# Row sums of attention in quarters: a head's columns dealt to two groups of 32 rows, inverses spread by small transfers

## The diff under test

For every half but the last (z < 15) a sum is four matmuls with 32 columns of ones instead of two with 64. A head's blocks of 32 queries are dealt in turn to two groups of 32 rows, so the sums of 512 queries lie in 256 columns of `ps[2][:, 1]`. `turn` transposes 256 columns, `invert` yields 8 inverses a row in `rz_part`, and SyncE issues eight SBUF-to-SBUF transfers of 32 rows x 32 bytes that put both groups' inverses into `rzT` in all rows of the head. `turn_back` waits for these. It is moved: for odd z from i = 1 to i = 2, for even z from i = 4 to i = 5, and `rotate(p + 1, 3)` now stands ahead of `normalise`. The last half keeps the old form.

```diff
--- before.py
+++ after.py
@@ -52,6 +52,8 @@
 ACC = (range(KB), range(KB, 2 * KB + 1))
 NA = sum(len(steps) - 1 for steps in ACC)
 NG = NS // 2
+KR = HALF // BT // 2
+QUARTER_COPIES = [(h, a, to) for h in range(2) for a in range(2) for to in range(2)]
 UNIT_AT = {0: 0, 1: 1, 3: 2, 5: 3}
 SUMS_BEFORE = {2: ["acc0"], 5: ["acc1", 9]}
 SUMS_AFTER = {1: ["first"]}
@@ -89,6 +91,16 @@
     qt, kb = STEPS[s]
     q0 = max(0, kb * P - qt * HALF)
     return q0, HALF - q0
+
+
+def in_quarters(z):
+
+    return z < 2 * NP - 1
+
+
+def turned(z):
+
+    return 16 * len(QUARTER_COPIES) * z if in_quarters(z - 1) else 16 * len(QUARTER_COPIES) * (z - 1) + 1
 
 
 def summed(p, k):
@@ -183,6 +195,7 @@
 
         qw = sb("qw", [P, NP, 2, 3, P], F32R)
         bb = sb("bb", [P, NP, D])
+        rz_part = sb("rz_part", [P, KR])
         rzT = sb("rzT", [P, HALF // BT])
 
 
@@ -230,7 +243,8 @@
         scores_done, exp_done, clip_done = sem("scores_done"), sem("exp_done"), sem("clip_done")
         pv_done, acc_done, sum_done = sem("pv_done"), sem("acc_done"), sem("sum_done")
         o_taken, o_done = sem("o_taken"), sem("o_done")
-        zT_ready, rzT_ready, rzb_ready = sem("zT_ready"), sem("rzT_ready"), sem("rzb_ready")
+        zT_ready, rz_part_ready, rzT_ready, rzb_ready = (
+            sem("zT_ready"), sem("rz_part_ready"), sem("rzT_ready"), sem("rzb_ready"))
         proj_o, x_attn = sem("proj_o"), sem("x_attn")
 
         block = ctx.enter_context(nc.Block())
@@ -283,6 +297,14 @@
             sp.dma_start(sin[:], sin_in).then_inc(tables, 16)
             sp.dma_start(cosf[:], cosf_in).then_inc(tables, 16)
             experts_loop(0)
+
+            for z in range(2 * NP - 1):
+                sp.wait_ge(rz_part_ready, z + 1)
+                if z > 0:
+                    sp.wait_ge(rzb_ready, z)
+                for h, a, to in QUARTER_COPIES:
+                    r, to = h * DL + a * BT, h * DL + to * BT
+                    sp.dma_start(rzT[to:to + BT, a * KR:(a + 1) * KR], rz_part[r:r + BT, :]).then_inc(rzT_ready, 16)
             sp.wait_ge(scores_done, NS * NP)
             experts(1)
             experts_loop(1)
@@ -598,13 +620,22 @@
                         pe.wait_ge(acc_done, NA * p + len(ACC[0]) - 1)
                     if k == "acc1":
                         pe.wait_ge(acc_done, NA * (p + 1))
+                    quarters = in_quarters(2 * p + (k not in ("first", "acc0")))
                     for h in range(2):
                         if k in ("acc0", "acc1"):
                             v = p_acc[:, h, q0:q0 + w]
                         else:
                             v = pr[:, (0 if k == "first" else NS * p + k) % NPB, h, 0:w]
-                        ins = nc.tensor.matmul(ps[2][h * DL:(h + 1) * DL, 1, q0:q0 + w], ones[:], v, start=first,
-                                               stop=last, skip_group_check=True)
+                        if quarters:
+                            v = v.rearrange("p (k a b) -> p a k b", a=2, b=BT)
+                            for a in range(2):
+                                r = h * DL + a * BT
+                                o = ps[2][r:r + BT, 1, q0 // 2:(q0 + w) // 2].rearrange("p (k b) -> p k b", b=BT)
+                                ins = nc.tensor.matmul(o, ones[:, 0:BT], v[:, a], start=first, stop=last,
+                                                       skip_group_check=True)
+                        else:
+                            ins = nc.tensor.matmul(ps[2][h * DL:(h + 1) * DL, 1, q0:q0 + w], ones[:], v, start=first,
+                                                   stop=last, skip_group_check=True)
                     ins.then_inc(sum_done, 1)
 
                 def turn_values(half):
@@ -1129,16 +1160,28 @@
 
                     p, qt = divmod(z, 2)
                     ve.wait_ge(sum_done, summed(p, "acc0" if qt == 0 else NS - 1))
-                    nc.vector.transpose(zT[:].rearrange("p a b -> p (a b)"), ps[2][:, 1, :]).then_inc(zT_ready, 1)
+                    w = HALF // 2 if in_quarters(z) else HALF
+                    nc.vector.transpose(zT[:].rearrange("p a b -> p (a b)")[:, 0:w], ps[2][:, 1, 0:w]
+                                        ).then_inc(zT_ready, 1)
 
                 def invert(z):
                     ve.wait_ge(zT_ready, z + 1)
-                    nc.vector.reciprocal(rzT[:], zT[:, :, 0]).then_inc(rzT_ready, 1)
+                    if in_quarters(z):
+                        if z > 0:
+                            ve.wait_ge(rzT_ready, turned(z))
+                        nc.vector.reciprocal(rz_part[:], zT[:, 0:KR, 0]).then_inc(rz_part_ready, 1)
+                    else:
+                        ve.wait_ge(rzT_ready, turned(z))
+                        nc.vector.reciprocal(rzT[:], zT[:, :, 0]).then_inc(rzT_ready, 1)
 
                 def turn_back(z):
-                    ve.wait_ge(rzT_ready, z + 1)
-                    nc.vector.transpose(rzb[:], rzT[:].unsqueeze(2).to_broadcast([P, HALF // BT, BT])
-                                        ).then_inc(rzb_ready, 1)
+                    ve.wait_ge(rzT_ready, turned(z + 1))
+                    if in_quarters(z):
+                        v = rzT[:].rearrange("p (a k) -> p k a", a=2).unsqueeze(3).to_broadcast([P, KR, 2, BT])
+                        o = rzb[:].rearrange("p (k a) b -> p k a b", a=2)
+                    else:
+                        v, o = rzT[:].unsqueeze(2).to_broadcast([P, HALF // BT, BT]), rzb[:]
+                    nc.vector.transpose(o, v).then_inc(rzb_ready, 1)
 
                 def normalise(z):
                     p, qt = divmod(z, 2)
@@ -1189,13 +1232,12 @@
                             invert(2 * p - 1)
                         if more:
                             rotate_add(p + 1, 1)
-                        if p > 0:
-                            turn_back(2 * p - 1)
                     if i == 2:
                         accumulate_rows(2 * k + 1)
                         if more:
                             rotate_low(p + 1, 0)
                         if p > 0:
+                            turn_back(2 * p - 1)
                             normalise(2 * p - 1)
                     if i == 3:
                         accumulate_rows(2 * k)
@@ -1208,13 +1250,14 @@
                         invert(2 * p)
                         if more:
                             rotate(p + 1, 2)
-                        turn_back(2 * p)
                     if i == 5:
                         if more:
                             rotate_add(p + 1, 2)
+                        turn_back(2 * p)
+                        if more:
+                            rotate(p + 1, 3)
                         normalise(2 * p)
                         if more:
-                            rotate(p + 1, 3)
                             rotate_add(p + 1, 3)
                             rotate_low(p + 1, 2)
                 turn(2 * NP - 1)
```

## What the kernel has to compute

```python
scores = jnp.clip(jnp.einsum('bhqd,bhkd->bhqk', q, k), -80.0, 80.0)
scores = jnp.where(causal[None, None], scores, -jnp.inf)
weights = jax.nn.softmax(scores / jnp.sqrt(jnp.float32(d_qk)), axis=-1)
attn = jnp.einsum('bhqk,bhkd->bhqd', weights, v)
```

## Where the time went without the edit

| What | Value |
|---|---|
| time, median of 3 runs | 527.33 us (527.18 to 528.33) |
| the profiled execution, its own time and its span | 529.77 us, 528.0 us |
| TensorE busy | 504.2 us, 95% of the span |
| VectorE busy | 439.8 us, 83% |
| ScalarE busy, GpSimd busy | 225.0 us (43%), 114.7 us (22%) |
| chain of waits, by engine | PE 90%, DVE 7%, DMA 1%, ACT 1% |
| attention stage from 180 to 360 us | TensorE busy throughout, granted clock 1.00, VectorE busy 17.36 to 19.77 us of every 20 |

### One profiled run, no edit

One profiled execution on the slowest core, in us unless ns is written; L12 is line 12 of the kernel. 1 busy time (PEld: TensorE's weight loads), 2 busy tenths in 40 slices (PEclk: granted clock), 3 DMA queues, 4 the chain that ended last, 5 costly groups with the idle time before them and its releaser, 6 DMA issues.

```text
span 528.0 us, 8318 instructions
## 1 busy us (share of the span) xinstructions
PE 504.2 (95%) x2938; PEld 386.5 (73%) x2938; DVE 439.8 (83%) x882; ACT 225.0 (43%) x355; POOL 114.7 (22%) x116
## 2 busy tenths in 40 slices
PE   5969999998989999999999999999999989999995
PEld 5758999997765665656566666666588778999995
DVE  6398998988878989989898989897934488899986
ACT  3443444444755343543435344534302453444441
POOL 5773433411321000000000000000151133335310
PEclk9888999999998999999999999999999998999999
DMA  7921111000000000000000000000220010211002
GB/s 251 418 99 41 40 47 53 1 0 2 1 1 0 1 2 1 1 0 1 1 1 1 0 2 1 1 0 1 81 79 1 0 41 20 61 40 40 0 1 80
DMA packets 9248, 18.67 MB, mean 35 GB/s; under 512 B 1280, under 2 KB 3328, under 8 KB 9088
## 3 DMA queue, kind: packets, MB, share of 16 engines
q1 hardware_dynamic: 8928, 18.22, 10.4%
q10 hardware_dynamic: 288, 0.02, 0.0%
HBM read 17.20 MB, written 1.05 MB: 35 GB/s over the span
## 4 chain that ended last, share of the span: by engine, by line
PE 90%; DVE 7%; DMA 1%; ACT 1%; SPq 1%; issue 0%; DVEq 0%; ACTq 0%
PE ps L241 21%; PE ps L242 19%; PE ps L243 19%; PE ps L584 13%; PE ps L695 5%; PE ps L606 5%; PE ps L551 3%; PE ps L554 1%; DVE x L982 1%; DVE m_lo L988 1%; DVE r_a L944 1%; DMA x<-in_x 1%; PE ps L409 1%; PE ps L485 1%; PE ps L521 1%; PE ps L443 1%
## 5 line engine op out<-in xcount | busy, mean ns | idle before, releaser
L823 ACT ACTIVATE pr<-ps 128x1024 f32<-128x1024 f32 (+1 forms) x96 | 77.4, 813 | 110.5 <-PE ps L243 109.8
L982 DVE SCALAR_TENSOR_TENSOR x<-ps,g_now,x 128x256 f32<-128x256 f32 x256 | 105.9, 475 | 18.6 <-PE ps L243 18.6
L314 POOL TENSOR_TENSOR w_hi<-w_raw,ones 128x512 fp32r<-128x512 f32 x36 | 38.0, 1055 | 319.8 <-DMA w_raw<-in_ffn 220.0
L241 PE MATMUL ps<-w_hi,m_hi 128*128 128x256 f32 x288 | 82.4, 286 | 10.3 <-DVE m_lo L988 10.3
L243 PE MATMUL ps<-w_hi,m_lo 128*128 128x256 f32 x288 | 82.3, 286 | 0.0
L242 PE MATMUL ps<-w_lo,m_hi 128*128 128x256 f32 x288 | 82.2, 286 | 0.0
L584 PE MATMUL ps<-pr,vv 128*64 128x512 f32 (+3 forms) x384 | 72.9, 501 | 0.0
L988 DVE TENSOR_TENSOR m_lo<-mm,m_hi 128x512 fp32r<-128x512 f32 x72 | 61.8, 858 | 10.4 <-ACT m_hi L749 9.5
L743 ACT ACTIVATE mm<-ps 128x512 f32<-128x512 f32 x72 | 43.1, 599 | 62.8 <-PE ps L243 56.7
L749 ACT CAST m_hi<-mm 128x512 fp32r<-128x512 f32 x72 | 44.8, 622 | 58.3 <-PE ps L243 58.1
L241 PEld LDWEIGHTS ps<-w_hi,m_hi 128*128 128x128 f32 x288 | 55.8, 194 | 14.8 <-DVE m_lo L988 5.9
(11 more groups left out here) (128 smaller groups left out, 875.4 us busy)
## 6 DMA issues: line engine op xcount, KB each, us to landing
w_raw<-in_ffn SPq DMA_DIRECT2D x36, 256.0 KB, 2.7
wo<-in_wo SPq DMA_DIRECT2D x1, 2048.0 KB, 12.9
x<-in_x SPq DMA_DIRECT2D x8, 128.0 KB, 2.7
out<-x SPq DMA_DIRECT2D x8, 128.0 KB, 1.8
uq<-in_uq SPq DMA_DIRECT2D x1, 512.0 KB, 5.9
uk<-in_uk SPq DMA_DIRECT2D x1, 512.0 KB, 6.7
qr<-in_qr SPq DMA_DIRECT2D x1, 512.0 KB, 7.5
qs<-in_qs SPq DMA_DIRECT2D x1, 512.0 KB, 8.1
```

The lines of the kernel that those rows point to most:

```text
L241: nc.tensor.matmul(o, ah, bh, start=start, stop=False, skip_group_check=True)
L823: nc.scalar.activation(pr[:, g % NPB, :, 0:w], ps[g % 2][:, :, 0:w], ACT.Exp, scale=SCALE).then_inc(exp_done, 1)
L982: nc.vector.scalar_tensor_tensor(out=x[:, t, :], in0=unit_out(half if j is None else m, b), scalar=0.5 if j is None else g_now[:, t, j:j + 1],
```

## A guess before measuring

The prediction took TensorE to set the attention stage's pace: 0.8 us saved on sums less 0.25 us for shape changes gives 0.55 us a pair, over some 7.3 of 8 pairs 4 us, hence 523.3 us, range 517 to 530.

## Measured

The edit cost 7.4% of the run time.

The changed kernel takes 567.38 us (median of 4 runs, 565.26 to 568.24) against 527.83 us of the kernel before beside it: ratio 1.074, 95% interval 1.071 to 1.078. It is slower by 39.6 us, far outside the forecast range. The profiled execution took 565.26 us with a span of 563.5 us.

What follows compares the result with a forecast made beforehand.

Steps and rivals of the forecast that it cites:

- the one on the transfers: Before turn_back: eight small transfers may make VectorE wait under 1 us, absorbed by its waiting for sums elsewhere in the pair.
- The size: Transfers before turn_back: a little over 3 us available, smallest nearby landing 1.8 us for 128 KB, VectorE's wait under 1 us.
- The absorption: In a head pair: VectorE's own waiting for the sums should absorb its wait of under 1 us for the transfers.
- That TensorE set the pace before: In the attention stage: TensorE's work makes up 90% of the chain of waits; VectorE and transfers matter only by holding it up.
- That four column groups overlap: Row sums on TensorE: if four groups overlap as two do now, streaming halves from 2.99 to 1.49 us a pair.
- The new sums: Quartered row sums on TensorE: 2.2 us a pair, with 0.35 us for five sums and 0.43 us for the widest.
- the changes of shape: Between sums and value products on TensorE: four added changes of matmul shape a pair, about 0.06 us each.
- The gain of a pair: Per head pair: 0.8 us saved on sums less 0.25 us for shape changes, so 0.55 us.
- the rate of one sum of 384 columns: Old row sums: 0.64 us for 384 columns, or 1.67 ns a column, prices a pair's 1792 columns at 2.99 us.
- The 26 us of the chain: Old row sums (L606) in the attention stage's chain of waits: 5% of the span, about 26 us.
- The strongest opposite case: Row sums: four groups don't stream beyond today's rate; shape changes and loads add 0.5 us a pair, 531 us; slower given 0.25.

## Afterwards

### Why the prediction was wrong

**The main cause.** The kernel takes 567.38 us, 39.6 us more than the kernel before, where 523.3 us in all had been forecast. It does so because VectorE, which runs its instructions in order, stands at `turn_back`, the transpose that needs the inverses, for 40.0 us in all: 0.56 to 5.31 us in 14 of the 15 quartered halves, until eight small transfers have landed that SyncE issues one after another. An issue takes 0.59 us, the last transfer is issued 4.35 us after the first, and its landing adds 1.7 us or more. With the transfers left out and the sums in quarters the kernel took 524.33 us; with the transfers and the old sums 569.43 us (one run); with half as many transfers of the same bytes 529.38 us.

**The step that failed** was the one on the transfers: eight small ones may make VectorE wait under 1 us, which its waiting elsewhere in the pair should absorb. Both halves of it missed.

- The size. It took the smallest landing time of the page, 1.8 us for a 128 KB transfer, as the price, and that was about right for one: 1.7 us in the median. It left out that one queue's issues stand in a row. From the end of the inversion to the landing of the last transfer passed 6.1 to 7.5 us (197.58 to 203.69 at the shortest, 278.80 to 286.34 at the longest), where VectorE had 2.8 us of work in between at even halves and 3.6 us at odd ones, beside 1.0 to 1.9 us of waiting for a sum.
- The absorption. VectorE's other wait, for the first sum of a pair, was 1.65 us before and 1.42 us without transfers, and it stayed at 1.0 to 1.9 us after, since TensorE ran late too: its value products wait for VectorE's clips. So the waits arrive in the time nearly whole. Over five pairs of the changed kernel they add up to 25.5 us, 5.11 us a pair; a pair takes 33.11 us, which is 5.24 us more than without transfers (27.87). Only small waits are absorbed in part: with half as many transfers VectorE waited 0.89 us a pair for them, and a pair took 0.42 us more than without.

**What held.** That TensorE set the pace before: with the sums quartered and no transfer the kernel gained 0.8% (0.6 to 1.1%). That four column groups overlap: 0.91 us became 0.46 us for 512 columns. The Trainium skill, "TensorEngine Tiling (Array Packing)", Key Properties, says that different tiles can load weights and multiply in parallel; this trace agrees, with eight loads of 0.11 us each within 0.16 us in front of these columns. The new sums, forecast at 2.2 us a pair, took 2.08 us, and the changes of shape, forecast at 0.25 us, 0.24 us.

**A term that was too small, and some luck.** The gain of a pair, forecast at 0.55 us, was 0.86 us in the run without transfers. What had been mis-sized is the old sums: 2.99 us a pair by the rate of one sum of 384 columns, 1.67 ns a column, but 3.26 us by the trace, since other sums were dearer (0.69 us for 384 columns of `p_acc`, 0.32 us for 128). The 26 us of the chain that the forecast itself named are 3.3 us a pair. That the run without transfers ended 3.8 us below the kernel before, close to the 4 us forecast, is in part luck: five pairs alone gained 4.3 us, and some of the gain was lost outside them: in the profiled executions that run reached the same point of its first pair 1.0 us later than the kernel before (171.40 against 170.44 us). No run shows why.

**The strongest opposite case** named in the forecast, that the groups would not overlap, did not come; the slower outcome came from the step that it had called harmless.

**The gain is there, but not where VectorE sets the pace.** With the transfers on VectorE's path the quartered sums are worth little: a pair takes 33.11 us with them and 33.41 us without, the kernel 567.38 us and 569.43 us (one run). Taken off that path it appears. With all eight transfers kept, and `turn_back` and `normalise` moved down VectorE's order, to 8.0 us or more behind the inversion, a pair took 27.87 us, as without transfers. The whole kernel still took 528.91 us, because the last quartered half has no work left to hide its transfer: VectorE waited 5.30 us, the output projection 4.64 us. With the last pair in the old form as well the kernel took 524.32 us, ratio 0.989 (0.983 to 0.995) to the kernel before. So the transfers cost nothing by themselves; their latency costs where somebody in order waits for it. The Trainium skill, "DMA: Bandwidth & Descriptors", Rules for kernel authors, says to issue a transfer early, compute, and wait for its semaphore late; these two runs agree, 528.91 and 524.32 us against 567.38.

**Left open.** How much of the loss is the waiting and how much a slower clock of TensorE that followed some of it (below) was not separated for the whole kernel. In the five pairs the clock cannot be much of it: the waits are 25.5 us of the 26.2 us by which these are longer than without transfers, and with the transfers and the old sums a pair took 33.41 us at a granted clock of 1.00 in four of five pairs and 0.95 in the other.

### What to carry to other kernels

Price a series of small transfers on one queue as the issues ahead of the last one times the distance of two issues, plus one landing (here 7 x 0.63 + 1.7 = 6.1 us, the shortest measured), and compare that with the work that the waiting engine has left in its own order before it needs the data. Slack elsewhere in the loop pays for little of a wait when the engine that leaves that slack is itself held by the waiting one (here some 0.5 us of 0.89 us a pair with half as many transfers, and next to nothing of the 5.11 us in the changed kernel). A latency that is hidden in every round is exposed in the last, so look at the tail of the loop by itself.

### What the runs showed of the hardware

Issuing a transfer of 1 KB on SyncE took 0.59 us in the median (0.51 to 1.41), a third of its landing time.

In the kernel before, TensorE's granted clock was 1.00 from 180 to 380 us. In the changed kernel it fell after some of TensorE's waits. TensorE waited 2.46 us until 221.19, and the windows from 215 us on (columns: window, length, busy of PE, PEld, DVE, ACT, POOL, then the granted clock, DMA share, GB/s) read:

```profile
215.00:220.00 5.00, 3.72 (x39) 2.42 (x37) 0.45 (x2) 1.97 (x4) 0.00 (x0) 1.00 0.04 5
220.00:225.00 5.00, 3.67 (x24) 1.70 (x24) 4.99 (x10) 1.39 (x3) 0.00 (x0) 0.67 0.00 0
225.00:230.00 5.00, 5.00 (x26) 3.21 (x26) 4.84 (x10) 1.89 (x2) 0.00 (x0) 0.99 0.00 0
```

A mean of 0.67 means that part of the 5 us ran at the lower level of 1.2 GHz. The two sums behind that wait show it on the timeline, in the first of these lines; the second is the same pair of sums without transfers:

```profile
222.77 0.87 PE L634 MATMUL ps<-pr,ones 128*32 128x128 f32 x16
```

```profile
216.86 0.54 PE L627 MATMUL ps<-pr,ones 128*32 128x128 f32 x16
```

With `turn_back` and `normalise` later in VectorE's order, the output projection behind its wait of 4.64 us had 0.52 granted from 380 to 385 us and 0.80 from 385 to 390. So a wait of TensorE can cost more than its own length. It did not always: after waits of 1.29 and 0.93 us (until 253.85 and 256.44) the changed kernel's granted clock was 0.66 from 255 to 260 us, after 1.30 and 0.93 us (until 353.18 and 355.78) it stayed at 1.00 from 355 to 360.
